# Where the routing of two top-2 expert layers is computed: half of it in the stage before, half inside the layer

**Profiler page.** One profiled execution on the slowest core, in us unless ns is written; L12 is line 12 of the kernel. 1 busy time (PEld: TensorE's weight loads), 2 busy tenths in 40 slices (PEclk: granted clock), 3 DMA queues, 4 the chain that ended last, 5 costly groups with the idle time before them and its releaser, 6 DMA issues. The chain is left out here.

```text
span 2055.8 us, 44854 instructions
## 1 busy us (share of the span) xinstructions
PE 1893.8 (92%) x13345; PEld 1479.9 (72%) x13345; DVE 1754.0 (85%) x5188; ACT 1450.0 (71%) x3812; POOL 152.2 (7%) x132
## 2 busy tenths in 40 slices
PE   4989899999999999979988796999999999999699
PEld 3877777777777777757868575677777777777477
DVE  6877799999999999967776798999999999999787
ACT  3647378778778777755563784778787787787587
POOL 0002300000000000000030331000000000000042
PEclk9999999999999999989999898999999999999799
DMA  2002100000000000000020320000000000000042
GB/s 69 1 1 70 51 11 6 8 8 3 11 6 5 11 6 5 1 21 1 1 62 1 114 82 26 12 4 8 8 3 11 7 4 11 6 5 1 13 112 82
DMA packets 68894, 44.65 MB, mean 22 GB/s; under 512 B 9280, under 2 KB 61584, under 8 KB 68752
## 3 DMA queue, kind: packets, MB, share of 16 engines
q1 hardware_dynamic: 68752, 43.15, 7.4%
HBM read 32.56 MB, written 2.10 MB: 17 GB/s over the span
## 5 line engine op out<-in xcount | busy, mean ns | idle before, releaser
L457 ACT ACTIVATE a_prob<-a_prob,a_neg_max 128x512 f32<-128x512 f32 (+3 forms) x1024 | 571.4, 562 | 246.4 <-DVE a_neg_max L533 246.4
L533 DVE CUSTOM_DVE_ANT_0 a_prob<-bank,a_rel 128x512 f32<-128x512 f32 (+3 forms) x1024 | 430.4, 485 | 9.5 <-issue 9.4
L381 PE MATMUL bank<-ident,a_prob 128*128 128x128 f32 x2560 | 374.4, 277 | 21.5 <-DVE a_prob L562 10.3
L381 PEld LDWEIGHTS bank<-ident,a_prob 128*128 128x128 f32 x2560 | 290.8, 141 | 111.4 <-ACT a_pt L462 45.0
L562 DVE TENSOR_SCALAR a_prob<-a_prob,a_inv 128x512 f32<-128x512 f32 (+3 forms) x1024 | 314.7, 381 | 4.5
L398 PE MATMUL bank<-a_pt,a_v 128*64 128x512 f32 (+3 forms) x2048 | 303.9, 439 | 0.0
L398 PEld LDWEIGHTS bank<-a_pt,a_v 128*64 128x64 f32 x2048 | 135.2, 136 | 153.3 <-issue 119.5
L462 ACT COPY a_pt<-bank 128x512 f32<-128x512 f32 x384 | 218.6, 570 | 4.0 <-PE bank L381 4.0
L457 ACT ACTIVATION_READ_ACCUMULATOR a_prob<-a_prob,a_neg_max 128x1 f32 x1024 | 198.3, 194 | 0.0
L342 PE MATMUL bank<-a_k_pair,a_q_pair 64*128 64x512 f32 (+3 forms) x1024 | 180.6, 345 | 7.9 <-DVE a_k_pair L549 7.9
L540 DVE COPY a_pt<-bank 128x512 f32<-128x512 f32 x256 | 174.9, 683 | 5.8 <-PE bank L381 5.7
(11 more groups left out here) (294 smaller groups left out, 3726.7 us busy)
## 6 DMA issues: line engine op xcount, KB each, us to landing
t_w<-in_L_ffn_w SPq DMA_DIRECT2D x64, 256.0 KB, 3.7
early<-in_L_ffn_w SPq DMA_DIRECT2D x32, 256.0 KB, 3.0
a_xt_seq<-pair_hi SPq DMA_DIRECT2D x64, 64.0 KB, 1.8
a_xt_seq<-pair_lo SPq DMA_DIRECT2D x64, 64.0 KB, 1.9
x_tokens<-in_L_attn_x SPq DMA_DIRECT2D x4, 512.0 KB, 7.2
out<-x_tokens SPq DMA_DIRECT2D x8, 256.0 KB, 2.4
early<-in_L_attn_w_qkv SPq DMA_DIRECT2D x2, 512.0 KB, 4.8
a_wo<-in_L_attn_w_out SPq DMA_DIRECT2D x2, 512.0 KB, 4.5
```

Source lines behind the costliest of these rows:

```text
L381: ins = pe.transpose(turn_to[c][:, col:col + P], prob[:, ring, u, src:src + P], ident[:])
L457: nc.scalar.activation(tile, tile, ACT.Exp, bias=neg_max[:, ring, o:o + 1], scale=-1.0, accum_out=total[:, ring, o:o + 1]).then_inc(s_e, 1)
L533: nc.vector.tensor_tensor_reduce(out=prob[:, ring, u, at:at + size], in0=score_at(u, i), in1=rel[:, T - size:T], scale=-slope, scalar=-MAS ...
```

**Starting point.**

| what | value |
| --- | --- |
| median of three runs | 2056.18 us (2055.09 to 2056.32) |
| the profiled execution's own time | 2057.62 us |
| its span in the profile | 2055.8 us |
| TensorE matmul (PE) | 1893.8 us busy, 92% |
| VectorE (DVE) | 1754.0 us busy, 85% |
| ScalarE (ACT) | 1450.0 us busy, 71% |
| GpSimd (POOL) | 152.2 us busy, 7% |
| mean granted TensorE clock | 0.974 of full |

**Computes.**

```python
x = x + 0.5 * soft_moe(layernorm(x))      # L0_ffn
x = x + attention_alibi(layernorm(x))     # L0_attn, 16 heads of 64, causal
x = x + 0.5 * soft_moe(layernorm(x))      # L0_ffn again
x = x + 0.5 * top_moe(layernorm(x))       # L1_ffn
x = x + attention_low_rank(layernorm(x))  # L1_attn, kv = (x @ w_kv_down) @ w_kv_up, 16 heads, causal
x = x + 0.5 * top_moe(layernorm(x))       # L1_ffn again

def top_moe(h):                           # routed per sequence, not per token
    probs = softmax(h.mean(axis=1) @ gate_w)          # 8 experts
    top_w, top_i = top_k(probs, 2)
    top_w = top_w / top_w.sum(axis=-1, keepdims=True)
    # for each sequence: sum over its two experts of
    #   top_w * (gelu(h @ w1[e] + b1[e]) @ w2[e] + b2[e])    128 -> 512 -> 128
```

**Change tried.** For the first four sequences, transposing, sums, logits, exponential and the choice of experts move into the stage before. In front of t1 the transposing was there already, and logits, exponential and choice are added at the end of `combine_and_turn`; attention's key, value and query weights are loaded in that stage too. In front of t2 all of it goes into the last three slots of `attend`, for the attention without ALiBi. The lead-in of a top-2 layer begins with the transfer of the four choices and the weights of sequences 0 and 1, and handles sequences 4, 5 and 6. Sequence 7 is transposed between the first layers of the first step's two experts; logits of sequences 4 to 7 follow in that step, and their exponential, choice and mixing weights in the step after. In t1 the four products of the key and value matrices stand at the head of TensorE's work, before the small product that spreads the first mixing weights.

```diff
+def gate_logits(core, pe, g, to, s_lg):
+    pe.matmul(to[0:HALF, 0:E_MOE], core.sums[:, HALF * g:HALF * (g + 1)], core.gate[:], start=True,
+              stop=True).then_inc(s_lg, 1)
+def shift_logits(core, dve, link, g, at, s_lg, s_neg):
+    dve.wait_ge(s_lg, 1)
+    link(nc.vector.tensor_scalar(logit, at[0:HALF, 0:E_MOE], 1.0 / T, None, ALU.mult))
+    nc.vector.tensor_reduce(core.neg[:, g], logit, AX, ALU.max, negate=True).then_inc(s_neg, 1)
+def gate_exp(core, act, g, s_neg, s_exp):
+    act.wait_ge(s_neg, 1)
+    core.nc.scalar.activation(core.prob[:, g], core.logit[:, g], ACT.Exp, bias=core.neg[:, g], scale=1.0,
+                              accum_out=core.total[:, g]).then_inc(s_exp, 1)
+def choose(core, dve, link, g, s_exp, s_ix):
+    dve.wait_ge(s_exp, 1)
+    link(nc.vector.reciprocal(core.inv[:, g], core.total[:, g]))
+    link(nc.vector.tensor_scalar(prob, prob, core.inv[:, g], None, ALU.mult))
+    link(nc.vector.max(best, prob))
+    nc.vector.max_index(core.index[:, g], best, prob).then_inc(s_ix, 1)
+    dve.wait_ge(s_ix, 1)
...
 attend, tensor engine
+                    if ends_at(b, k, PAIRS + 1):
+                        turn_after(after[0])
+                        turn_after(after[1])
                     if "O" in work:
                         output(b, k - 3)
                     if "A" in work:
                         sum_values(b, k - 2)
+                    if ends_at(b, k, PAIRS + 2):
+                        turn_after(after[2])
+                        turn_after(after[3])
+                        pe.wait_ge(s_ta, 3 * N_PAIRS)
+                        pe.wait_ge(s_sum, HALF)
+                        gate_logits(core, pe, 0, ys[0], s_lg)
...
 attend, scalar engine, end of a slot
+                    if ends_at(b, k, PAIRS):
+                        norm_root(core, act, st, slice(0, TT * HALF), s_var, s_root, 2)
+                    if ends_at(b, k, PAIRS + 1):
+                        after_high(after[0])
+                        after_high(after[1])
+                    if ends_at(b, k, PAIRS + 2):
+                        after_high(after[2])
+                        after_high(after[3])
+                        gate_exp(core, act, 0, s_neg, s_exp)
...
 attend, vector engine, end of a slot
+                    if ends_at(b, k, PAIRS):
+                        dve.wait_ge(s_stat, TT * HALF)
+                        norm_chain(core, dve, link, st, slice(0, TT * HALF), s_var, s_root, 2)
+                        normed_after(after[0])
+                        normed_after(after[1])
+                    if ends_at(b, k, PAIRS + 1):
+                        normed_after(after[2])
+                        low_after(after[0])
+                        normed_after(after[3])
+                        low_after(after[1])
+                    if ends_at(b, k, PAIRS + 2):
+                        low_after(after[2])
+                        low_after(after[3])
+                        shift_logits(core, dve, link, 0, ys[0], s_lg, s_neg)
+                        choose(core, dve, link, 0, s_exp, s_ix)
...
 combine_and_turn, vector engine
                 xt_low(3)
+                shift_logits(core, dve, link, 0, xt_bank[0], s_lg, s_neg)
                 add(HALF + 3)
                 stats(HALF + 3)
+                choose(core, dve, link, 0, s_exp, s_ix)
...
 top_moe, tensor engine
                 if att is not None:
+                    pe.transpose(bank[0][:, 0:P], att.wkd, ident[:]).then_inc(s_kd, 1)
                     pe.wait_ge(s_kdt, 1)
+                    for c in range(4):
+                        up = (wk, att.wv)[c // 2]
+                        pe.matmul(bank[c][:], wkd_t[:], up[:, T * (c % 2):T * (c % 2) + T], start=True,
+                                  stop=True).then_inc(s_kv, 1)
+                pe.wait_ge(s_ones, 1)
+                spread(0)
+                for b in range(HALF, B - 1):
                     turn_tokens(b)
                 if att is not None:
+                    pe.wait_ge(s_full, 4)
...
                 def first():
                     first_layer(0, 0)
+                    turn_tokens(B - 1)
                     first_layer(0, 1)
+                    pe.wait_ge(s_xl, HALF)
                     second_layer(0, 0, 0)
+                    pe.wait_ge(s_sum, HALF)
+                    gate_logits(core, pe, 1, bank[7], s_lg)
...
 top_moe, scalar engine
                 def first():
                     gelus(0, 0, 0)
+                    xt_high(B - 1)
                     gelus(0, 0, 1)
...
                 def step(b, s):
                     gelus(b, s, 0)
                     copy_out(b - 1, 1 - s)
+                    if isinstance(b, int):
+                        gate_exp(core, act, 1, s_neg, s_exp)
                     gelus(b, s, 1)
...
 top_moe, vector engine
+                weigh(0)
+                norm_chain(core, dve, link, st, tiles, s_var, s_root, 1, meanwhile=lambda: copy_mix(0))
+                normed(HALF)
+                normed(HALF + 1)
+                xt_low(HALF)
+                normed(HALF + 2)
+                xt_low(HALF + 1)
+                normed(HALF + 3)
+                xt_low(HALF + 2)
```

More of the change, by code:

```diff
@@ L71, in __init__ @@
         self.sums = self.sb("sums", [P, B])
+        self.logit, self.prob, self.best = (self.sb(name, [HALF, 2, E_MOE]) for name in ("logit", "prob", "best"))
+        self.neg, self.total, self.inv, self.pair_sum = (self.sb(name, [HALF, 2, 1])
+                                                         for name in ("neg", "total", "inv", "pair_sum"))
+        self.index = self.sb("index", [HALF, 2, 8], U32)
         self.bank = [ctx.enter_context(nc.psum_tensor(f"bank{i}", [P, 512], F32)) for i in range(8)]
@@ L156, in __init__ @@
             self.kv = sb("kv", [P, 2, H * DH])
+        self.wkd, self.wv = w.get("wkd"), w.get("wv")
 def attention(core, att):
@@ L222, in attend, with ends_at @@
         s_bias = sem("bias_added")
+        route = not alibi
+        if route:
+            xt_full = sb("xt_full", [P, 2, T])
+            s_sum, s_lg, s_neg, s_exp, s_ix = sem("summed"), sem("logits"), sem("neg_max"), sem("exp"), sem("index")
+        after = (B, B + 1, B + 2, B + 3)
+        def ends_at(b, k, slot):
+            return route and isinstance(b, int) and b == B - 1 and k == slot
         def rest_at(b, k):
@@ L283, in _, with turn_after @@
             def _(pe):
+                def turn_after(j):
+                    pe.wait_ge(s_xn, j + 1)
+                    if j >= B + 2:
+                        pe.wait_ge(s_xl, j - 1)
+                    else:
+                        pe.wait_ge(s_sh, 8 * N_PAIRS)
+                    for t in range(TT):
+                        ins = pe.transpose(xs[j % 2][:, P * t:P * t + P], xn[:, j % 2, t], ident[:])
+                    ins.then_inc(s_turned, 1)
                 def turn_rest(j):
@@ L482, in rest_high, with after_high @@
                     nc.scalar.copy(xt_hi[:, rest[j]], (turn0, turn1)[j % 2][:]).then_inc(s_xh, 1)
+                def after_high(j):
+                    b = j - B
+                    act.wait_ge(s_turned, j + 1)
+                    nc.scalar.copy(xt_hi[:, b], xs[j % 2][:]).then_inc(s_xh, 1)
+                    if b >= 2:
+                        act.wait_ge(s_sum, b - 1)
+                    nc.scalar.activation(xt_full[:, b % 2], xs[j % 2][:], ACT.Copy,
+                                         accum_out=core.sums[:, b:b + 1]).then_inc(s_sum, 1)
                 norm_root(core, act, st, rest_tiles, s_var, s_root, 1)
@@ L587, in normed, with normed_after, low_after @@
                     ins.then_inc(s_xn, 1)
+                def normed_after(j):
+                    if j >= B + 2:
+                        dve.wait_ge(s_turned, j - 1)
+                    for t in range(TT):
+                        tile = TT * (j - B) + t
+                        ins = nc.vector.tensor_scalar(xn[:, j % 2, t], x[:, tile], st["mean"][:, tile:tile + 1],
+                                                      st["rstd"][:, tile:tile + 1], ALU.subtract, ALU.mult)
+                    ins.then_inc(s_xn, 1)
+                def low_after(j):
+                    b = j - B
+                    dve.wait_ge(s_xh, j + 1)
+                    dve.wait_ge(s_sum, b + 1)
+                    nc.vector.tensor_tensor(xt_lo[:, b], xs[j % 2][:], xt_hi[:, b].bitcast(F32),
+                                            ALU.subtract).then_inc(s_xl, 1)
                 def rest_low(j):
@@ L659, in soft_moe @@
         if att is None:
[L660 removed]
+            combine_and_turn(core, pre, combine_t, expert_out, half_inv, att_in)
         else:
@@ L1324, in combine_and_turn, with _ @@
         s_sum = sem("summed")
+        s_lg, s_neg, s_exp, s_ix = sem("logits"), sem("neg_max"), sem("exp"), sem("index")
+        s_att = sem("attention_weights_in")
         with nc.Block() as block:
+            @block.sync
+            def _(sp):
+                for to, source in att_in:
```

(157 more changed lines are left out.)

63 lines of the change are left out of this document (16 added, 47 removed).

**After the run.** Change in run time: +1.1%.

| what | before | after |
| --- | --- | --- |
| median of four runs | 2055.64 us (2054.43 to 2056.32) | 2077.9 us (2077.71 to 2080.36) |
| ratio, after to before | | 1.0112, 95% interval 1.0094 to 1.0129 |
| the profiled execution's own time | 2057.62 us | 2078.07 us |
| its span | 2055.8 us | 2076.1 us |
| TensorE busy | 1893.8 us, 92% | 1905.8 us, 92% |

The changed kernel takes 22.3 us more, where 6 us less was forecast.

The account below looks back on a forecast made before the run. Where the change acts, TensorE was taken to starve behind a chain of normalizing, transposing, copying, choosing and loading. Gains of 7 and 4 us less 5 us give 6 us, so 2050 us, range 2043 to 2056.

Parts of the forecast that it names:

- 7 + 4 - 5 = 6: Whole kernel: 7 us gained before t1, 4 us before t2, 2.5 us per layer charged; sum 6 us faster.
- the strongest way to a slower kernel: Added ScalarE work stalls TensorE 4.6 us per layer, GpSimd's splitting slows normalization 2.7 us per layer: 2060 us; slower chance 0.12.
- The lead-in of t1: Stage before t1's first expert product: that product comes at 1147 in place of 1153.98, 7 us gained.
- The forecast wait: t1 lead-in: VectorE waits mid-normalization for the spreading product, behind four products taking up to 7.6 us.
- two terms under it: t1 lead-in: four key and value products take up to 7.6 us; three sequences then take about 7 us.
- The lead-in of t2: Attention's end to t2's first product: attention ends 9 us later, lead-in needs some 12 us; 4 us gained.
- The steps: Inside the layers' steps: sequence 7's turning and copies, an Exp and two table loads; 2.5 us charged per layer.

**Why the prediction was wrong.**

It forecast 2050 us, 6 us less than before; the measured median is 2077.9 us, 22.3 us more.

**The main cause.** The change leaves VectorE's program two instructions shorter ahead of the loop of the second attention. In its new place the loop moves one more 8 KB packet of instructions at each of its six turns, the jumps back to its start (107 packets in place of 101). VectorE stands 3.1 us in place of 0.8 us before the first work of the new round, TensorE stands 2.6 us with it (15.7 us in six turns, 1.8 before), and then it works for a while at the lower clock. Attention takes 680.1 us in place of 653.0. What shows it: the kernel before, with two idle instructions ahead of that loop left out (increments of a semaphore on which nothing waits) and nothing else changed, took 2080.95 us against 2053.92; the changed kernel, with the loop put back by two such instructions, took 2051.34 us, and with it 40 instructions further on 2050.82 us. Moving ScalarE's loop did nothing: the changed kernel with it 40 further on took 2081.03 us, the kernel before with it 2 further on 2054.29 us.

**The step that failed** is the sum itself, "7 + 4 - 5 = 6". It has terms for the stages into which work moves and none for the loop between them, and gives no reason for putting that loop at nothing. Attention lost 26.6 us between the two profiled executions, more than four times the whole sum. Of it 13.9 us is the longer stand of VectorE at the turns (18.6 - 4.7), and 2.4 us are longer stands before the statistics of each finished sequence (3.5 - 1.1). The other 10.3 us build up in the first 11 us of a round, 0.8 to 2.3 us a turn, and nothing is added later in the round, as the starts of ScalarE's instructions in the two traces show. In these first 10 us TensorE's mean granted clock was 0.69 to 0.85, and 1.00 before; the kernels with the loop in the better place show neither the lower clock nor the delay. That the lower clock makes it is argued from this, as no run held the clock up. The side named as the strongest way to a slower kernel, ScalarE's added work and GpSimd's splitting inside the layers, with 2060 us, missed it in the same manner.

**The lead-in of t1: 7 us forecast.** Right in sum, a little too much, and in part by luck. From the last addition before the layer to its first expert product the executions took 27.0 us in the mean without the change and 20.7 with it, 6.3 us less. The forecast wait was there: VectorE stood 4.13 us for the small product behind the four key and value products. But two terms under it were mis-sized and partly made up for each other. The four products took 6.0 us and not up to 7.6, as the granted clock rose from 0.50 in the first two to 0.78 in the last two, so VectorE went on at 1137.45 and not near 1140; and what follows for the three sequences took 10.7 us and not 7. The first eight normalizations there, beside GpSimd's splitting, took 4.79 us; in the kernel before the first eight took 2.14 us while GpSimd stood idle:

```profile
1133.92 2.14 DVE L1813 TENSOR_SCALAR t_xn<-x_tokens,t_st_mean,t_st_rstd 128x128 f32<-128x128 f32 x8
```

The difference, 2.65 us, is what the prediction had charged, as 2.7 us a layer, only on its way to a slower kernel.

**The lead-in of t2: 4 us forecast.** A little too little. From the third-last addition of a head pair to t2's first product it was 35.2 us and is 29.9, 5.3 us less, although attention ends 17.8 us behind that addition (1943.66 to 1961.48) and not 9.9 (1920.22 to 1930.11). Those 7.9 us had been forecast as 9, and the 11.8 us from there to the first product as some 12.

**The steps: 2.5 us forecast as given back in each layer.** Nearly right: 2.9 us in t2 and 3.9 us in t1. Executions of the kernel without the change lie 3.0 us apart here in t1 (110.50 to 113.48), so the second is known to a few us only. The forecast named ScalarE's added work and its slack there. What TensorE waits for in the first step of t2 is the remainder of sequence 7 (`pair_lo`), which VectorE forms behind other work of its own; that wait is 1.1 to 2.1 us in the four kernels with the change and absent without it. What makes up the rest is open.

These four come to -4.8 us. With the loop put back, the timed runs gave a ratio of 0.9984 (0.9974 to 0.9994), which is 1.2 to 5.3 us faster. So the local forecast of 6 us was of the right sign and somewhat too large, and the changed kernel with the two instructions put back is the faster one.

**What stays open.** Where the boundary lies that the loop has crossed. A reading that fits: if the place to which the loop jumps holds only the last one or two instructions of a packet, the jump fetches that packet, uses it up at once, and has to wait for the next. The order of the packets at a turn agrees with it (the first work of the round comes behind one packet more, 2.5 us later), and so does that two instructions are enough. The start of the loop against the packets' borders was not read, and no run moved the loop in single steps.

The Trainium skill, "Trainium Architecture — The Big Picture", section "The software stack", gives 64 bytes for an instruction; by that, an estimate, a packet of 8 KB holds 128 instructions, and a loop of 408 touches four packets or five according to its start. No run here shows the size of an instruction; the traces count five packets in a round of the kernel before and six after, one more each time than this estimate.

The Trainium skill, "Runtime: NRT & Kernel Launch", section "Instruction fetch mechanics", says that a taken branch whose target is outside the two blocks held makes the engine wait for a transfer. The traces agree: there is a stand at all six turns, 0.7 to 1.0 us in the better place and 2.9 to 3.3 in the worse. It gives 16 KB for a block; in the queue concerned the packets here are 8 KB (0.88 MB in 107).

**What to carry to other kernels.**

When instructions are added to or taken from an engine's program ahead of a loop, compare the loop's turn time and the number of instruction packets before and after; here two instructions cost six packets and 27 us, more than the change could win. Where an engine stands at each turn for "issue" and the packets went up by the number of turns, move its loop by a few idle instructions, time that, and judge the change only then. A forecast that sums up the stages that change should still carry a chance for the loops that only move.

**What the runs showed of the hardware.**

- A loop of the same instructions in VectorE took 80.2 us a round or about 85, according to whether 2007 or 2005 listed instructions stand ahead of it; with 2045 ahead it was 80.2 again. The stand at the turn was 0.7 to 1.0 us in one place and 2.9 to 3.3 in the other, in both kernels.
- Packets of instructions at a turn come one behind the other, 2.2 to 2.8 us apart in the turn shown. In the better place the first work of the round runs 2.0 to 2.3 us behind one of them, in the worse 1.8 to 2.1 us behind the next, at all turns of all seven profiled executions. A page hardly shows them: 107 packets fill 0.1% of the DMA engines' time.
- TensorE, at full clock before, stood 2.74 us and had a mean granted clock of 0.70 over the 10 us that followed, with products 0.43 us apart and not 0.23; at the other five turns it was 0.69 to 0.85. With the stands the loop lost more than their own length: 27 us in all, of which the longer stands of VectorE are 16.
